# A recommendation tower on one core: three more embedding tables looked up by one-hot products, three fewer gathered

**Trace summary.** How to read it: one execution, slowest core, us unless ns; L and a number is a source line. 1 busy time by engine, 2 the same in 40 slices (tenths; PEclk the granted TensorE clock), 3 DMA queues, 4 the chain that set the end, 5 groups by cost and what they waited for, 6 DMA issues and landing times.

```text
span 108.5 us, 2414 instructions
## 1 busy us (share of the span) xinstructions
PE 102.0 (94%) x948; PEld 83.0 (77%) x948; DVE 75.6 (70%) x125; ACT 71.0 (65%) x138; POOL 68.2 (63%) x84
## 2 busy tenths in 40 slices
PE   4999999999999999999997999989999699899991
PEld 4597686776867768677885899966999499788960
DVE  1499999999999999999802469992579410369101
ACT  4299699999999999999943649482249102337210
POOL 3777877877778877777977787787877730000000
PEclk9999999999999999999999999999999999999999
DMA  3888954758679675899921122211112110000000
GB/s 51 357 283 237 338 213 97 283 97 278 130 279 232 194 282 177 239 233 399 355 85 48 48 57 53 50 48 48 53 50 54 48 48 0 0 6 0 0 0 1
DMA packets 6282, 14.78 MB, mean 136 GB/s; under 512 B 1840, under 2 KB 1973, under 8 KB 6272
## 3 DMA queue, kind: packets, MB, share of 16 engines
q1 hardware_dynamic: 4330, 10.68, 30.2%
q0 software_dynamic: 1920, 3.94, 13.3%
q10 hardware_dynamic: 22, 0.02, 0.1%
HBM read 14.64 MB, written 0.00 MB: 135 GB/s over the span
## 4 chain that ended last, share of the span: by engine, by line
POOL 58%; PE 19%; issue 16%; DMA 4%; ACT 1%; DVE 0%; DVEq 0%; POOLq 0%
POOL gath L380 44%; POOL table L380 10%; PE bank L735 5%; PE bank L720 5%; POOL rest L385 4%; PE gram L694 4%; DMA table<-in_tbl,idx 2%; DMA idx<-in_ids_cols 2%; PE bank L730 2%; PE bank L709 2%; PE bank L679 1%; DVE h2w L603 0%; PE bank L740 0%; ACT xT L526 0%; ACT y_rows L515 0%
## 5 line engine op out<-in xcount | busy, mean ns | idle before, releaser
L380 POOL DMA_INDIRECT gath<-in_tbl,idx x45 | 47.9, 1065 | 14.4 <-issue 10.1
L669 PE MATMUL bank<-onehot,parts 128*128 128x512 f32 x176 | 44.9, 409 | 0.0
L669 PEld LDWEIGHTS bank<-onehot,parts 128*128 128x128 f32 x176 | 33.6, 196 | 7.8 <-issue 0.7
L558 DVE TENSOR_TENSOR onehot<-gram,row 128x1536 fp32r<-128x1536 f32 x22 | 37.7, 1743 | 1.5 <-PE gram L652 1.5
L694 PEld LDWEIGHTS gram<-xT 128*64 128x64 f32 x512 | 15.3, 138 | 2.5 <-ACT xT L523 1.1
L694 PE MATMUL gram<-xT 128*64 128x54 f32 x512 | 16.0, 223 | 1.1 <-ACT xT L523 0.7
L380 POOL DMA_INDIRECT table<-in_tbl,idx x15 | 14.2, 945 | 4.4 <-issue 3.4
L483 ACT ACTIVATE onehot<-distance 128x512 fp32r<-128x512 f32 x22 | 13.9, 634 | 0.7
L466 ACT CAST parts<-table 128x1024 fp32r<-128x1024 f32 (+1 forms) x12 | 11.7, 972 | 3.3 <-DMA table<-in_tbl 2.0
L550 DVE TENSOR_TENSOR parts<-table,parts 128x1024 fp32r<-128x1024 f32 (+1 forms) x12 | 13.5, 1121 | 0.0
L479 ACT ACTIVATE distance<-ids_bc,minus_row 128x512 f32<-128x512 int32 x18 | 12.9, 717 | 0.0
(11 more groups left out here) (45 smaller groups left out, 74.1 us busy)
## 6 DMA issues: line engine op xcount, KB each, us to landing
table<-in_tbl SPq DMA_DIRECT2D x11, 512.0 KB, 4.9
ids_bc<-in_ids_rows SPq DMA_DIRECT2D x9, 256.0 KB, 4.2
wp<-in_w_pairs SPq DMA_DIRECT2D x1, 768.0 KB, 7.0
gath<-in_tbl,idx POOLq DMA_INDIRECT x45, 4.4
w_sb<-in_w SPq DMA_DIRECT2D x1, 512.0 KB, 7.6
dense_qj<-in_dense_qj SPq DMA_DIRECT2D x1, 256.0 KB, 6.9
denseT<-in_dense_t SPq DMA_DIRECT2D x1, 256.0 KB, 5.1
wd<-in_w_dense_a SPq DMA_DIRECT2D x1, 256.0 KB, 4.9
```

Of the source, the lines that this page charges most:

```text
L380: nc.gpsimd.indirect_dma_start(gathered(t, s), None, tables[GATHERED[s]], bass.IndirectOffsetOnAxis(idx[:, t * TABLES + GATHERED[s]:t * TA ...
L558: nc.vector.tensor_tensor(onehot[:, i % 2, c, :], bcast_bank(i, "vector").unsqueeze(1).broadcast_to([P, len(chunks), BATCH]), row[:, c].un ...
L669: last = nc.tensor.matmul(dst, parts[:, i % 2, part, c * DIM:(c + 1) * DIM], onehot[:, i % 2, c, :], start=(c == 0 and part == 0), stop=(c ...
```

**Starting point.**

| | before |
|---|---|
| median of 3 executions | 110.24 us (110.15 to 111.96) |
| the profiled execution: time, span | 110.27 us, 108.5 us |
| PE busy | 102.0 us (94%) |
| DVE busy | 75.6 us (70%) |
| ACT busy | 71.0 us (65%) |
| POOL busy | 68.2 us (63%) |
| TensorE clock granted | 1.0 throughout |

**Computes.**

```python
# ids (512, 26), tbl_f (ROWS[f], 128), W_top1 (607, 512), W_top2 (512, 256), W_top3 (256, 1), all f32
# ROWS: eleven tables of 1000 rows, six of 1250, eight of 12500, one of 125000
e = jnp.stack([tbl_f[ids[:, f]] for f in range(26)], axis=1)
combined = jnp.concatenate([dense[:, None, :], e], axis=1)          # (512, 27, 128)
interactions = jnp.einsum('bfd,bgd->bfg', combined, combined)
iu, ju = jnp.triu_indices(27, k=1)
z = jnp.concatenate([dense, interactions[:, iu, ju]], axis=1)
h = jnp.concatenate([z, dense], axis=1)
h = jnp.maximum(h @ W_top1 + b_top1, 0.0)
h = jnp.maximum(h @ W_top2 + b_top2, 0.0)
y = h @ W_top3
```

**Modification.** Three tables of 1250 rows (0, 2 and 5) are now looked up by one-hot products too, padded to 1280 rows in ten chunks; in each half of five chunks VectorE makes four and ScalarE one. Twelve tables are still gathered, in three groups of four a tile. Eight of the twelve groups are turned between the one-hot tables, two of these behind the last one. The later steps are put in another order, the ids for the rounding borrow another buffer, the last tile's gathered rows go into the first tile's place, and the dense weights' sum overwrites one of its terms.

The diff, cut where it only makes a constant depend on the table, renames a buffer, or pads the inputs:

```diff
@@ -37,11 +37,13 @@
 ROWS = [1250, 1000, 1250, 125000, 12500, 1250, 1000, 1000, 12500, 12500, 1000, 1250, 12500,
         1000, 12500, 1000, 1000, 1250, 12500, 12500, 1250, 1000, 1000, 12500, 1000, 1000]
 
-ONEHOT = [1, 6, 7, 10, 13, 15, 16, 21, 22, 24, 25]
+ONEHOT = [1, 6, 7, 0, 10, 13, 15, 2, 16, 21, 22, 5, 24, 25]
 GATHERED = [t for t in range(TABLES) if t not in ONEHOT]
 NOH, NG = len(ONEHOT), len(GATHERED)
-CHUNKS = 8
-PADDED_ROWS = P * CHUNKS
+CHUNKS = [-(-ROWS[t] // P) for t in ONEHOT]
+CHUNKS = [n + n % 2 for n in CHUNKS]
+WIDTHS = sorted(set(CHUNKS))
+MOST = max(CHUNKS)
 PARTS = 2
 SLOT_FEATURE = [1 + t for t in ONEHOT] + [1 + t for t in GATHERED] + [0]
 DENSE_SLOT = FEATURES - 1
...
@@ -58,18 +60,23 @@
 GROUP = 4
 GROUPS = [list(range(g, min(g + GROUP, NG - GROUP) if g < NG - GROUP else NG)) for g in (NG - GROUP, *range(0, NG - GROUP, GROUP))]
 RING = 4
-GROUP_BEHIND = {1: 1, 3: 1, 5: 1, 7: 1, 8: 1, 9: 1}
+GROUP_BEHIND = {2: 1, 3: 1, 5: 1, 7: 1, 9: 1, 11: 1, 13: 2}
 EARLY_GROUPS = sum(GROUP_BEHIND.values())
 WARM_UP = 7
 HALVES = 2
 SPREAD_REGION = {"vector": 0, "scalar": 1}
 EARLY_REGION = 1
 SCALAR_SPREADS = 2
-SCALAR_CHUNKS = 1
+SCALAR_CHUNKS = {8: (1, 1), 10: (1, 1)}
 FILL = 10
 REST = 256
 LATE_TILE = TILES - 1
 PARTS_OF_H1 = [[(0, 1), (2, 3)]] * (TILES - 1) + [[(0, 1), (2,), (3,)]]
+
+
+def scalar_chunks(i, half):
+
+    return sum(sum(SCALAR_CHUNKS[CHUNKS[k]]) for k in range(i)) + sum(SCALAR_CHUNKS[CHUNKS[i]][:half + 1])
 
 
 def cast_pieces(i):
...
@@ -156,11 +163,10 @@
         parts = range(len(PARTS_OF_H1[t]))
         return [("head", t, part) for part in parts] + [("layer1", t, part) for part in parts]
 
-    steps += gram(0, 0) + take(1) + gram(0, 1) + take(1) + gram(0, 2) + gram(0, 3) + [("sum",)]
-    steps += moves(0) + grams(1)
-    steps += moves(1) + layer1(0) + take(4) + [("layer2", 0)] + grams(2)
-    steps += take(2) + moves(2) + layer1(1) + take(1) + [("layer2", 1)] + layer1(2) + take(1)
-    steps += [("group_rest", *steps[-1][1:])] + grams(3) + moves(3)
+    steps += gram(0, 0) + take(1) + gram(0, 1) + gram(0, 2) + gram(0, 3) + [("sum",)] + moves(0) + grams(1)
+    steps += moves(1) + layer1(0) + grams(2) + [("layer2", 0)]
+    steps += take(2) + moves(2) + layer1(1) + take(1) + [("group_rest", LATE_TILE, len(GROUPS) - 1), ("layer2", 1)]
+    steps += layer1(2) + grams(3) + moves(3)
     return steps + [("layer2", 2)] + last_layer1(3) + [("layer2", 3), ("turn",)]
 
 
...
@@ -178,7 +184,7 @@
     if s[0] in ("dense", "pair", "group_rest", "turn"):
         return ("scalar",)
     if s[0] == "group":
-        return ("vector",) if s[1] > 1 and s[2] in (0, 2) else ("scalar",)
+        return ("vector",) if s[1] > 1 and s[2] == 0 else ("scalar",)
     if s[0] == "layer1":
         return ("vector",) if s[2] == 1 else ("scalar",)
     return ("vector",) if s[0] == "layer2" else ()
...
@@ -309,9 +315,7 @@
 
         def gathered(t, s):
 
-            if t < LATE_TILE:
-                return gath[:, t, s, :]
-            return table[:, s // CHUNKS, s % CHUNKS * DIM:(s % CHUNKS + 1) * DIM]
+            return gath[:, t % LATE_TILE, s, :]
 
         def bank_at(s):
 
...
@@ -328,12 +332,16 @@
             def load_table(i):
                 if i >= 3:
                     sp.wait_ge(parts_ready, cast_number(i - 2, 0))
-                sp.dma_start(table[:, i % 3, :], tables[ONEHOT[i]].rearrange("(p c) d -> p (c d)", c=CHUNKS)
+                sp.dma_start(table[:, i % 3, 0:CHUNKS[i] * DIM],
+                             tables[ONEHOT[i]].rearrange("(p c) d -> p (c d)", c=CHUNKS[i])
                              ).then_inc(table_loaded[i], 16)
 
             def spread_ids(i):
+                if i == SCALAR_SPREADS + 1:
+
+                    sp.wait_ge(ids_rounded, 1)
                 if i >= SCALAR_SPREADS + 2:
-                    sp.wait_ge(onehots_ready["scalar"], HALVES * SCALAR_CHUNKS * (i - 1))
+                    sp.wait_ge(onehots_ready["scalar"], scalar_chunks(i - 2, 1))
                 sp.dma_start(ids_bc[:, i % 2, :], ids_rows[i:i + 1, :].broadcast_to([P, BATCH])
                              ).then_inc(ids_bc_loaded[i], 16)
 
...
@@ -365,16 +373,17 @@
             pool.wait_ge(ident_zeroed, 1)
             nc.gpsimd.affine_select(out=ident[:], in_=ident[:], compare_op=ALU.not_equal, fill=1.0, base=0,
                                     pattern=[[-1, P]], channel_multiplier=1).then_inc(ident_ready, 1)
-            nc.gpsimd.iota(row[:], [[1, CHUNKS]], base=0, channel_multiplier=CHUNKS,
-                           allow_small_or_imprecise_dtypes=True).then_inc(row_ready, 1)
-            nc.gpsimd.iota(minus_row[:], [[-1, CHUNKS]], base=0, channel_multiplier=-CHUNKS,
-                           allow_small_or_imprecise_dtypes=True).then_inc(minus_row_ready, 1)
+            for n in WIDTHS:
+                nc.gpsimd.iota(row[n][:], [[1, n]], base=0, channel_multiplier=n,
+                               allow_small_or_imprecise_dtypes=True).then_inc(row_ready, 1)
+                nc.gpsimd.iota(minus_row[n][:], [[-1, n]], base=0, channel_multiplier=-n,
+                               allow_small_or_imprecise_dtypes=True).then_inc(minus_row_ready, 1)
 
             pool.wait_ge(idx_loaded, 16)
             for t in range(TILES):
                 if t == LATE_TILE:
 
-                    pool.wait_ge(parts_ready, cast_number(NOH, 0))
+                    pool.wait_ge(bank_full, USE[("group", 0, len(GROUPS) - 1)] + 1)
                 for g, group in enumerate(GROUPS):
                     for s in group:
                         nc.gpsimd.indirect_dma_start(
...
@@ -405,15 +414,16 @@
         def scalar_ids(i):
             return bcast_bank(i, "scalar") if i < SCALAR_SPREADS else ids_bc[:, i % 2, :]
 
-        def half_chunks(half):
-
-            n = CHUNKS // HALVES
+        def half_chunks(i, half):
+
+            n = CHUNKS[i] // HALVES
+            by_scalar = SCALAR_CHUNKS[CHUNKS[i]][half]
             chunks = list(range(half * n, half * n + n))
-            return chunks[:n - SCALAR_CHUNKS], chunks[n - SCALAR_CHUNKS:]
+            return chunks[:n - by_scalar], chunks[n - by_scalar:]
 
         def cast_columns(i, piece):
 
-            n = CHUNKS * DIM // cast_pieces(i)
+            n = CHUNKS[i] * DIM // cast_pieces(i)
             return slice(piece * n, piece * n + n)
 
         def moves(s, classes):
...
@@ -657,19 +668,18 @@
                         nc.tensor.transpose(bank[0][:, 0, 0:P], ident[:], ident[:])
                 if s[0] == "onehot":
                     i = s[1]
-                    for c in range(CHUNKS):
-                        if c % (CHUNKS // HALVES) == 0:
-                            half = HALVES * i + c // (CHUNKS // HALVES)
-                            pe.wait_ge(onehots_ready["scalar"], SCALAR_CHUNKS * (half + 1))
-                            pe.wait_ge(onehots_ready["vector"], half + 1)
-                            piece = c // (CHUNKS // HALVES)
-                            if piece < cast_pieces(i):
-                                pe.wait_ge(parts_ready, cast_number(i, piece) + 1)
+                    for c in range(CHUNKS[i]):
+                        if c % (CHUNKS[i] // HALVES) == 0:
+                            half = c // (CHUNKS[i] // HALVES)
+                            pe.wait_ge(onehots_ready["scalar"], scalar_chunks(i, half))
+                            pe.wait_ge(onehots_ready["vector"], HALVES * i + half + 1)
+                            if half < cast_pieces(i):
+                                pe.wait_ge(parts_ready, cast_number(i, half) + 1)
                         for part in range(PARTS):
                             last = nc.tensor.matmul(dst, parts[:, i % 2, part, c * DIM:(c + 1) * DIM],
                                                     onehot[:, i % 2, c, :],
                                                     start=(c == 0 and part == 0),
-                                                    stop=(c == CHUNKS - 1 and part == PARTS - 1))
+                                                    stop=(c == CHUNKS[i] - 1 and part == PARTS - 1))
                     last.then_inc(bank_full, 1)
                 elif s[0] == "group":
                     _, t, g = s
...
@@ -683,9 +693,12 @@
                     n = len(UNITS) * t + u
                     wait_slots(t, u)
                     first_quad, quads = UNITS[u]
-                    if n == 0:
-
-                        wait_evicted("scalar", [s for s in EVICTIONS["scalar"] if early_group(s)][-1])
+                    if t == 0 and u // 2 == EARLY_REGION:
+
+                        for engine, evictions in EVICTIONS.items():
+                            early = [s for s in evictions if early_group(s)]
+                            if early:
+                                wait_evicted(engine, early[-1])
                     if t >= 1:
                         pe.wait_ge(staged, n - len(UNITS) + 1)
                     for q in range(quads):
```

(40 more changed lines are left out.)

**Forecast.** The prediction took VectorE to set the one-hot stage's pace, with TensorE nearly always busy behind it. Its sum was 110.24 us + 17.4 us for three tables - 5.1 us for transposes and waits = 122.5 us, range 120.3 to 124.8.

**Effect.** Change in run time: +10.3%.

| | before | after |
|---|---|---|
| median | 110.23 us (10 runs, 110.12 to 111.96) | 121.52 us (10 runs, 121.5 to 121.59) |
| the profiled execution: time, span | 110.27, 108.5 us | 121.50, 119.6 us |
| ratio to before, 95% interval | | 1.1029 [1.1018, 1.104] |
| PE, DVE, ACT, POOL busy | 102.0, 75.6, 71.0, 68.2 us | 114.6, 91.7, 81.2, 60.0 us |

The change makes the kernel 11.3 us slower. Two of the ten executions before (111.92 and 111.96 us) are in the slower of two states, and the ratio leaves them out. In the slices of the span after the change, the one-hot stage reaches to about slice 24 instead of 21, and each slice is a little longer.

A forecast was written before the change was run, and what follows sets the result against it.

The forecast's parts named there:

- 17.4 us more for three ten-chunk tables on VectorE: One-hot stage: three tables of ten chunks, at about 5.8 us of VectorE each, add 17.4 us.
- 5.1 us less for transposes and waits behind the one-hot stage: Behind the one-hot stage on TensorE: about 3.2 us of transposes and waits of 0.9, 0.5 and 0.5 us go.
- The price of a table: VectorE, one-hot stage: two four-chunk comparisons and a 1280-column subtraction, 6.15 us, about 5.8 us with overlap.
- a path of 15 us: GpSimd's gathers: some 15 us leave, claimed off the path; if they set the end, near 94 us; chance of faster 0.02.
- GpSimd end near 70 us: GpSimd, twelve gathers fewer: ends near 70 us, before the longer one-hot stage, so nothing waits for it.
- the term for the wait on the last gathered rows: Behind the one-hot stage on TensorE: the wait for the last gathered rows can go, worth only 0.9 us.
- late transposes in bank: TensorE behind the one-hot stage: 39 transposes into bank, 5.4 us, become 16; about 3.2 us goes.
- two waits for ScalarE's evictions: TensorE behind the one-hot stage: 0.5 us for a ScalarE eviction and 0.5 us ahead of the last pair products can go.
- A second step: One-hot stage: VectorE, without idle time, sets the pace at 4.44 us a table; TensorE's 20 products against 16 need less.

**Why the prediction was right, and the step that was off.**

The prediction was 122.5 us: 17.4 us more for three ten-chunk tables on VectorE, and 5.1 us less for transposes and waits behind the one-hot stage. Measured were 121.52 us against 110.23 us.

**The main cause is shown.** Three more tables in the one-hot stage cost 17.4 us of VectorE, and VectorE sets the pace of that stage in the changed kernel. Its last comparison began at 52.08 us before and at 69.47 us after. With 30 products of TensorE (7.2 us) left out of the changed kernel, it took 121.59 us, no less than its 121.52 us. With those products left out and VectorE's subtraction for the three new tables cut from 1280 to 128 columns (3.6 us), it took 117.93 us, 3.6 us less.

**The price of a table was right in part by luck.** It was read from the rows of the old tables: two comparisons, scaled from three to four chunks (predicted 2.32 us each, measured 2.28 us), and one subtraction, scaled from 1024 to 1280 columns (1.51 and 1.48 us). That makes 6.15 us, 0.11 us too much, since part of each instruction is a fixed cost: a comparison of 2048 columns took 2282 ns and one of 1536 took 1749 ns, 533 ns for 512 columns, which leaves 150 ns that do not grow. The overlap of the instructions' ends is 0.25 us a table in the new tables as in the prediction's old ones, and would have left 5.9 us; the prediction shrank the price in proportion instead and said 5.8 us. The two slips cancel, and 5.8 us is what was measured (17.4 us for three).

**The gathers were not a path of 15 us.** The chain that ended last ran over GpSimd for 58% of the old span, and yet leaving out twelve of the sixty gathers there, by which the last one ended 15.6 us earlier, saved 1.2 to 2.2 us. GpSimd's row of gathers and TensorE's row of products ran side by side and came to the same place at nearly the same time; the chain names only the one that came last. That is why removing gathers could not pay for the one-hot tables. The prediction let GpSimd end near 70 us in the changed kernel, before the one-hot stage does. It ended at 75.7 us, 2 us after the last one-hot product: its gathers took 1.15 us each, against 1.05 us in the old kernel with twelve left out. No transpose waited for them.

**The step that was off** is the term for the wait on the last gathered rows, put at 0.9 us because the old trace shows TensorE idle for 0.85 us there. It is 2.2 us. In the old kernel's profiled execution TensorE had already lost 1.1 us in the first one-hot table (16 products in 5.68 us; 4.54 us in the trace with twelve gathers fewer and in that of the changed kernel) and never made it up: its last table began 1.14 us later than with fewer gathers, while VectorE's last comparison began at the same time within 0.02 us. That loss took the place of waiting, since the rows landed at 85.08 us in any case. With twelve gathers left out the old kernel took 108.03 us, or 109.06 us in other executions, and with half of the first table's products left out as well 107.95 us at the full clock; with only those products left out it stayed at 110.22 us. So the wait seen in one trace was the price of the gathers less the lag hidden behind them.

The sum with the measured terms: 110.2 + 17.4 (VectorE's stage) - 3.1 (late transposes in bank, 5.4 us to 2.3 us) - 0.9 (two waits for ScalarE's evictions, 0.5 us each in the page, 0.47 and 0.46 us in the timeline) - 2.2 (gathered rows) = 121.4 us, against 121.52 us. The same 1.1 us can be found from the other side. The last one-hot product ended at 57.46 us before and at 73.60 us after, so the stage as TensorE ends it grew by 16.1 us and not by 17.4 us, and what TensorE does behind it shrank from 51.0 to 46.0 us. That 5.0 us is so near the predicted 5.1 us only because both take the wait as the old trace has it. No run parts the transposes that left from the new order of the later steps, so the 3.1 us are read from the rows and not tested. The prediction also counted 39 late transposes in the old kernel; its rows have 22 + 15 = 37, and 21 of them went. By that count its 3.2 us would have been 3.1 us.

**A second step was too easy in its words.** The prediction said that VectorE sets the pace of the old stage because it has no idle time there, and that TensorE's work for the new tables would easily fit behind it. TensorE had no idle time there either: from the second table to the last it took 4.47 us a table, as VectorE did (4.46 us), and in the profiled execution TensorE was the later of the two. In the changed kernel a ten-chunk table takes 4.77 us of products, 0.42 us for spreading the ids and 0.41 us for a turned group, 5.6 us in all, where VectorE needs 5.8 us. With 3.6 us taken from VectorE alone only 1.4 us were gained (120.12 us). The number was hardly hurt, since VectorE is still the slower of the two, but a reader who took from it that VectorE alone should be relieved would be disappointed.

TensorE looked busy at 9.6 to 10.0 us of every ten in the changed kernel's stage, and yet 7.2 us of its work could go without any gain. The Trainium skill, Perfetto Trace Analysis, section Identifying the Most-Contended Engine, says that the busy share of products does not tell how near TensorE is to its limit, and names that of the weight loads as one of two measures in its place. The weight loads were busy for 7.2 us of ten there, and with VectorE relieved TensorE took over after 1.4 us in a stage of some 60 us. Neither share told this; leaving work out of each engine did.

Left open: no trace was taken of an execution of the old kernel with twelve gathers fewer at 109.06 us. That it is a late first table that makes it 1 us longer is argued from the sizes (1.14 us and 1.02 us) and from the run with half of the first table's products left out as well, in whose trace a lag of 1.41 us came through in full. Why GpSimd's single gathers take longer in one trace than in another is open too.

**What to carry to other kernels.**

Before work is moved from one engine's row to another's, the row that receives it is priced at its full rate, here 5.8 us of VectorE a table, and the one that is relieved by the wait that ends last, here at most 2.2 us for fifteen microseconds of gathers. Where two rows meet at nearly the same time, the idle time shown at the meeting can be less than what the later one costs: ask where the earlier one had been late before. An engine without idle time sets the pace only if the others have some; in the old stage neither VectorE nor TensorE had any. Where two engines are balanced, a cut of one is worth only the small distance to the other (1.4 of 3.6 us), and a cut of both is worth all of it.

**What the runs showed of the hardware.**

TensorE's first products run at a slower rate while the granted clock in the page's rows is 1.00, and the moment at which they become faster differs from execution to execution. The groups of TensorE from 9.5 to 10.5 us, first before, then after:

```profile
L669 PE MATMUL bank<-onehot,parts 128*128 128x512 f32 x4 | 1.9, 628 | 0.0
```
```profile
L679 PE MATMUL bank<-onehot,parts 128*128 128x512 f32 x6 | 1.5, 390 | 0.0
```

A product of 512 columns takes 628 ns in one and 390 ns in the other, in the first one-hot table of both, and TensorE had been busy without a wait since 1.52 us in both. The Trainium skill, TensorE: Matmul & The Clock Gate, section What you observe, shows such a step from slow to fast matmuls and says that its moment shifts from run to run. The traces agree that it shifts: the same first table took 5.68 us before, 4.54 us after and in the old kernel with fewer gathers, 4.37 us in the changed kernel with VectorE's cut, 4.98 us with TensorE's and 4.18 us with both. That it is the clock is not shown here, since the rows have 1.00 on both sides of the step.

The granted clock itself fell in two traces, both of the old kernel with half of the first table's products left out. Between 8 and 12 us TensorE was busy for 2.89 us of four there (2.57 us with twelve gathers left out as well), with an idle time of 1.21 us before its next products at 12.11 us; between 12 and 16 us the granted clock was 0.57 (0.59), and 16 products took 5.51 us (5.38 us) instead of 3.92 us. The Trainium skill, TensorE: Matmul & The Clock Gate, section What's actually happening, names 1.2 and 2.4 GHz as the two levels; by them 0.57 is a mean over those 4 us, mostly at the lower one. What such a fall costs in the end depends on who waits: with the gathers left out as well, three executions with a mean granted clock of 0.98 took 109.45 to 109.56 us and those with 1.0 took 107.95 to 108.34 us. With all gathers in place they are 110.52, 110.56, 110.58 and 111.92 us against 110.17 to 110.30 us, but the unchanged old kernel has executions of 110.56 to 110.66 us at a clock of 1.0 too, so those 0.3 us need not be the clock.
